# Reordering the opening of a fused decoder layer, its seam in halves, and one variance sum

### Which function is being tuned?

```python
x = x + ssm(layernorm(x))            # Mamba-2 style: in-projection, causal conv of 4 taps + silu,
                                     # dt = softplus, decayed sums over the past, gate, rms norm, out-projection
x = x + experts(layernorm(x), ids)   # 4 experts chosen by token id: silu(h @ G.T) * (h @ U.T) @ D
x = x + retention(layernorm(x))      # conv of 2 taps, q k v g, 16 heads, a choice of 2 by a router, linear
                                     # attention over the axis of 4, per-head layer norm, out-projection

# inside ssm
zxbcdt = x @ W_in.T
xBC = silu(causal_conv(zxbcdt[..., 512:1280], conv_w))
yz = y * (z * sigmoid(z))
yn = yz * rsqrt(mean(yz * yz, -1) + 1e-5) * norm_w
return yn @ W_out.T

# inside retention
mu, var = mean(o, -1), var(o, -1)
o = (o - mu) / sqrt(var + 1e-5)
```

### What does the change do?

The load of `lead` is issued ahead of batch 2. TensorE projects both first tiles of batches 0 and 1 before it turns batches 2 and 3, and two groups of fillers go. ScalarE takes the first taps in the new order. GpSimd normalises the second tile of batches 2 and 3. The seam is computed as tiles 0-1, 2 and 3 in a bank for each half; gate and addition go half by half, the last addition on GpSimd too, and ScalarE squares a half before it copies that half's turn. For head group 0 the squares enter the variance sum ahead of the epsilon term.

```diff
--- before.py
+++ after.py
@@ -51,8 +51,8 @@
 UNITS_FIRST = [m for m, _ in UNITS[:FIRST]]
 
 
-WARM_LOAD = (6, 2, 2)
-WARM_START, WARM_GATE, WARM_NORM, WARM_TURN, WARM_SCALE, WARM_ROUTE, WARM_HEADS = 12, (2, 1), 2, 2, 5, 2, (2, 2)
+WARM_LOAD = 6
+WARM_START, WARM_TURN_YZ, WARM_NORM, WARM_TURN, WARM_SCALE, WARM_ROUTE, WARM_HEADS = 12, 1, 2, 2, 5, 2, (2, 2)
 
 
 PAIR_AT = [sum(B - d for d in range(lag)) for lag in range(B)]
@@ -187,7 +187,7 @@
             "in_lead in_dt in_wx in_decay in_z in_cbm in_own in_out in_experts in_route in_heads in_last")
         pool_const, stats, var_log1, rstd_ready, hT_ps, hT_sb = sems(
             "pool_const stats var_log1 rstd_ready hT_ps hT_sb")
-        h_ready = sem("h_ready")
+        h_ready, h_pool_ready = sem("h_ready"), sem("h_pool_ready")
         dt_ps, u_ready, sp_act, dt_ready, dta_ready, scanned, w_exp, w_heads_ready, w_past_ps, dt_own_ps, dt_own_sb, ex_ps, \
             ex_sb, w_past_ready = sems(
             "dt_ps u_ready sp_act dt_ready dta_ready scanned w_exp w_heads_ready w_past_ps dt_own_ps dt_own_sb ex_ps ex_sb "
@@ -291,8 +291,8 @@
 
             load(flat(x_all[:, 0, :, :], "p c d"), t["x_past"][0], in_x[0])
             load(flat(x_all[:, 1, :, :], "p c d"), t["x_past"][1], in_x[1])
+            load(lead[:, :], t["lead"], in_lead)
             load(flat(x_all[:, 2, :, :], "p c d"), t["x_past"][2], in_x[2])
-            load(lead[:, :], t["lead"], in_lead)
             load(flat(x_all[:, 3, :, :], "p c d"), t["x_past"][3], in_x[3])
             load(flat(w_dt[:, :, :], "p k n"), t["w_dt"], in_dt)
             load(flat(w_x[:, 1:MB, :, :], "p m k n"), t["w_1"], in_wx)
@@ -323,6 +323,7 @@
 
                 pe.wait_ge(h_ready, b + 1)
                 if b >= 2:
+                    pe.wait_ge(h_pool_ready, b - 1)
                     pe.wait_ge(hT_sb, b - 1)
                 for c in range(C):
                     for kd in range(KD):
@@ -420,7 +421,7 @@
 
             pe.wait_ge(ident_ready, 1)
             transpose_h(0)
-            keep_warm(WARM_LOAD[0], FIRST_WARM_BANK)
+            keep_warm(WARM_LOAD, FIRST_WARM_BANK)
             transpose_h(1)
             pe.wait_ge(in_lead, 16)
             pe.wait_ge(hT_sb, 1)
@@ -428,10 +429,9 @@
             first_channels(1, 0)
             pe.wait_ge(hT_sb, 2)
             first_channels(0, 1)
+            first_channels(1, 1)
             transpose_h(2)
             transpose_h(3)
-            first_channels(1, 1)
-            keep_warm(WARM_LOAD[2], FIRST_WARM_BANK)
             step_sizes()
             pe.wait_ge(in_wx, 32)
             own_channels(0)
@@ -499,12 +499,13 @@
                                           xc[:, m, 2 * pair + i, c * P:c * P + ROWS[c]], ident[:, :])
                 mm.then_inc(past_tok_ps, 1)
 
-            def seam(done, bank, first_tile, tiles):
-
+            def seam(first_tile, tiles):
+
+                bank, at = SEAM_BANKS[first_tile // 2], first_tile % 2 * P
                 for c in range(C):
-                    pe.wait_ge(past_src_ready, done)
+                    pe.wait_ge(past_src_ready, past_units(UNITS.index((first_tile + tiles - 1, 1)) + 1))
                     for b in range(B):
-                        mm = pe.matmul(PS[b * OWN:(b + 1) * OWN, bank, 0:tiles * P], cb_past[0:ROWS[c], c, b * OWN:(b + 1) * OWN],
+                        mm = pe.matmul(PS[b * OWN:(b + 1) * OWN, bank, at:at + tiles * P], cb_past[0:ROWS[c], c, b * OWN:(b + 1) * OWN],
                                        past_src[0:ROWS[c], b // 2, c, b % 2, first_tile * P:(first_tile + tiles) * P],
                                        start=(c == 0), stop=(c == C - 1))
                 mm.then_inc(seam_ps, 1)
@@ -537,13 +538,15 @@
             past_by_token(9)
             pe.wait_ge(term_ready, 2)
             pe.wait_ge(cb_past_sb, 1 + C)
-            seam(past_units(len(UNITS)) - 1, SEAM_BANKS[0], 0, MZ - 1)
-            seam(past_units(len(UNITS)), SEAM_BANKS[1], MZ - 1, 1)
+            seam(0, 2)
+            seam(2, 1)
+            seam(3, 1)
 
 
             pe.wait_ge(past_taps[HALO], len(UNITS))
             for i in range(2):
-                keep_warm(WARM_GATE[i])
+                if i:
+                    keep_warm(WARM_TURN_YZ)
                 pe.wait_ge(yz_ready, i + 1)
                 for m in range(2 * i, 2 * i + 2):
                     mm = pe.transpose(PS[:, YZT_BANKS[i], m % 2 * P:(m % 2 + 1) * P], yz[:, m * P:(m + 1) * P], ident[:, :])
@@ -636,18 +639,21 @@
                                pairs(pv[:, 0, :, :], lag).rearrange("p n t -> p (n t)"), start=(lag == 0), stop=(lag == B - 1))
             mm.then_inc(o_ps, 1)
 
-            def variance(kd):
-                pe.matmul(PS[:, VAR_BANKS[kd], 0:P], heads_m[:, kd, :], eps_own[:, :], start=True, stop=False)
+            def squares_of_head(kd):
                 pe.wait_ge(sq3_ready, kd + 1)
-                pe.matmul(PS[:, VAR_BANKS[kd], 0:P], heads_m[:, KD, :], o_sq[:, kd, :], start=False, stop=True)\
-                  .then_inc(var_ps, 1)
+                return pe.matmul(PS[:, VAR_BANKS[kd], 0:P], heads_m[:, KD, :], o_sq[:, kd, :], start=(kd == 0), stop=(kd == 1))
+
+            def eps_of_head(kd):
+                return pe.matmul(PS[:, VAR_BANKS[kd], 0:P], heads_m[:, kd, :], eps_own[:, :], start=(kd == 1), stop=(kd == 0))
 
             pe.wait_ge(lag_sums, B - 1)
             pe.matmul(PS[:, O_BANKS[1], 0:P], route_m[:, KD, :], pairs(pv[:, 1, :, :], 0).rearrange("p n t -> p (n t)"),
                       start=True, stop=True).then_inc(o_ps, 1)
+            squares_of_head(0)
             pe.wait_ge(eps_ready, 1)
-            for kd in range(KD):
-                variance(kd)
+            eps_of_head(0).then_inc(var_ps, 1)
+            eps_of_head(1)
+            squares_of_head(1).then_inc(var_ps, 1)
             keep_warm(WARM_HEADS[0])
             for kd in range(KD):
                 pe.wait_ge(og_ready, kd + 1)
@@ -693,13 +699,12 @@
             turned(1)
             act.wait_ge(in_lead, 16)
             first_tap_of_first(0, 0)
+            first_tap_of_first(1, 0)
             deviation(3)
-            first_tap_of_first(1, 0)
             first_tap_of_first(0, 1)
+            first_tap_of_first(1, 1)
             turned(2)
             turned(3)
-            act.wait_ge(first_ps, 2 * FIRST)
-            first_tap_of_first(1, 1)
 
             def own_first_tap():
                 act.wait_ge(own_ps, 2)
@@ -806,13 +811,12 @@
                 act.activation(yz_sq[:, half_hid], yz[:, half_hid], ACT.Square, scale=float(HID) ** -0.5,
                                accum_out=ms[:, i:i + 1]).then_inc(sq_ready, 1)
 
-            squares(0)
             for i in range(2):
+                squares(i)
                 act.wait_ge(yzT_ps, i + 1)
                 act.activation(yzT[:, 2 * i:2 * i + 2, :],
                                PS[:, YZT_BANKS[i], 0:2 * P].rearrange("p (m t) -> p m t", t=P), ACT.Copy)\
                    .then_inc(yzT_sb, 1)
-            squares(1)
 
             act.wait_ge(x1_ready, 1)
             act.activation(x1_sq[:, :], x1[:, :], ACT.Square, scale=float(D) ** -0.5, accum_out=ms2[:, :]).then_inc(ms2_ready, 1)
@@ -883,9 +887,22 @@
             pool.memset(one_col[:, :], 1.0).then_inc(pool_const, 1)
             pool.memset(dta_from[:, :, PAST:], 0.0).then_inc(pool_const, 1)
             pool.memset(w_heads[:, :, PAST:], 0.0).then_inc(pool_const, 1)
-            for b in range(B):
+
+            def own_columns(b):
                 pool.wait_ge(hT_sb, b + 1)
                 pool.tensor_copy(hT_own[:, :, b * OWN:(b + 1) * OWN], hT[:, :, b, PAST:]).then_inc(hT_own_ready, 1)
+
+            def normalised(b):
+                pool.wait_ge(rstd_ready, b + 1)
+                pool.tensor_scalar(x_all[:, b, 1, :], x_all[:, b, 1, :], mv[:, b, 1, 0:1], rs[:, b, 1:2],
+                                   ALU.subtract, ALU.mult).then_inc(h_pool_ready, 1)
+
+            own_columns(0)
+            normalised(2)
+            own_columns(1)
+            normalised(3)
+            own_columns(2)
+            own_columns(3)
 
 
 
@@ -959,10 +976,14 @@
             pool.tensor_tensor(own_term[:, :], own_term[:, :], terms[:, NL - 1, :], ALU.add).then_inc(own_sum, 1)
             pool.wait_ge(own_sum, 2)
             pool.tensor_tensor(y_own[:, :], own_term[:, :], z[:, :], ALU.mult).then_inc(own_sum, 1)
-            for lv in range(NL - 1):
-                pool.wait_ge(own_sum, lv + 3)
-                pool.wait_ge(term_ready, lv + 2)
-                pool.tensor_tensor(y_own[:, :], y_own[:, :], terms[:, lv, :], ALU.add).then_inc(own_sum, 1)
+            pool.wait_ge(own_sum, 3)
+            pool.wait_ge(term_ready, 2)
+            pool.tensor_tensor(y_own[:, :], y_own[:, :], terms[:, 0, :], ALU.add).then_inc(own_sum, 1)
+            pool.wait_ge(own_sum, 4)
+            pool.wait_ge(term_ready, 3)
+            for half in range(2):
+                mine = slice(half * HID // 2, (half + 1) * HID // 2)
```

(30 more changed lines are left out.)

### What did one profiled run look like?

The page is one execution under the profiler, slowest core; times in us unless marked ns, Lnnn a source line. Parts: engine busy times, 40 slices in busy tenths (PEclk is TensorE's granted clock), DMA queues, the critical chain, the costliest instruction groups (busy, mean ns, idle before and its releaser), DMA issues.

```text
span 79.1 us, 1445 instructions; the slowest of 8 cores (77.7 to 79.1 us)
## 1 busy us (share of the span) xinstructions
PE 73.2 (93%) x512; PEld 54.2 (69%) x512; DVE 53.2 (67%) x143; ACT 41.7 (53%) x108; POOL 31.0 (39%) x53
## 2 busy tenths in 40 slices
PE   4999699999999999899999999998999999998960
PEld 4999597659447475534565344687998889985750
DVE  0166569989999992999989976704557170719440
ACT  5024448544668989844669891352221052468610
POOL 3000110104919939999999995212200030040000
PEclk9999999999999999999999999999999999999999
DMA  1989999899999751000000000000000000000002
GB/s 12 267 86 205 237 332 322 237 306 288 204 289 297 255 190 51 1 0 0 0 0 0 0 0 0 12 0 0 0 0 0 0 0 0 0 8 0 0 0 66
DMA packets 4135, 7.25 MB, mean 92 GB/s; under 512 B 416, under 2 KB 2208, under 8 KB 4000
## 3 DMA queue, kind: packets, MB, share of 16 engines
q1 hardware_dynamic: 3984, 7.10, 33.1%
q10 hardware_dynamic: 144, 0.07, 0.3%
HBM read 7.03 MB, written 0.13 MB: 90 GB/s over the span
## 4 chain that ended last, share of the span: by engine, by line
PE 60%; DVE 14%; DMA 10%; ACT 7%; issue 3%; SPq 2%; DVEq 0%
PE PS L391 10%; DMA x_all<-in_x_past 10%; DVE xc L1053 5%; PE PS L575 5%; PE PS L581 4%; PE PS L482 4%; PE PS L607 4%; PE PS L377 4%; PE PS L367 3%; PE PS L498 2%; PE PS L555 2%; PE PS L339 2%; PE PS L450 2%; SPq L287 2%; ACT xc L725 2%
## 5 line engine op out<-in xcount | busy, mean ns | idle before, releaser
L1053 DVE SCALAR_TENSOR_TENSOR xc<-PS,lead_sb,xc 128x446 f32<-128x446 f32 (+2 forms) x24 | 15.0, 672 | 1.5 <-ACT xc L667 1.4
L367 PE MATMUL PS<-ones 128*128 128x128 f32 x72 | 12.5, 328 | 1.1 <-DVE ones L989 1.1
L367 PEld LDWEIGHTS PS<-ones 128*128 128x128 f32 x72 | 11.6, 240 | 1.4 <-DVE ones L989 1.1
L391 PE MATMUL PS<-hT,w_x 128*128 128x448 f32 x24 | 10.3, 552 | 0.0
L725 ACT ACTIVATE xc<-xc 128x448 f32<-128x448 f32 x10 | 5.6, 572 | 3.4 <-DVE xc L1053 3.4
L940 POOL TENSOR_TENSOR src<-xsd,ex_slot 128x512 f32<-128x512 f32 x6 | 6.3, 1085 | 0.0
L498 PEld LDWEIGHTS PS<-ident_sb,xc 128*128 128x128 f32 (+1 forms) x32 | 3.6, 133 | 3.8 <-issue 2.0
L391 PEld LDWEIGHTS PS<-hT,w_x 128*128 128x128 f32 x24 | 4.1, 190 | 2.8 <-issue 2.6
L995 DVE BATCH_NORM_STATS2 st<-x_all 128x6 f32<-128x256 f32 x8 | 3.0, 416 | 4.1 <-DMA x_all<-in_x_past 4.1
L888 POOL COPY hT_own<-hT 128x64 f32<-128x64 f32 x4 | 0.9, 236 | 12.0 <-ACT hT L679 12.0
L1090 DVE TENSOR_TENSOR past_src<-PS,w_past 128x512 f32<-128x512 f32 x8 | 5.4, 681 | 0.3 <-PE PS L498 0.3
(11 more groups left out here) (195 smaller groups left out, 153.8 us busy)
## 6 DMA issues: line engine op xcount, KB each, us to landing
x_all<-in_x_past SPq DMA_DIRECT2D x4, 256.0 KB, 4.7
experts_w<-in_ctxT SPq DMA_DIRECT2D x1, 1024.0 KB, 16.0
w_z<-in_w_z SPq DMA_DIRECT2D x1, 512.0 KB, 10.4
w_out_sb<-in_w_out SPq DMA_DIRECT2D x1, 512.0 KB, 13.2
cb_m<-in_cb_masks SPq DMA_DIRECT2D x1, 448.0 KB, 8.8
w_x<-in_w SPq DMA_DIRECT2D x1, 384.0 KB, 7.6
lead_sb<-in_lead SPq DMA_DIRECT2D x1, 305.0 KB, 7.7
w_qk<-in_w_qk SPq DMA_DIRECT2D x1, 256.0 KB, 12.5
```

What stands on the lines that cost most here:

```text
L367: pe.matmul(PS[:, bank, 0:P], ones[:, :], ones[:, :], start=True, stop=True)
L391: mm = pe.matmul(unit_psum(n), w_tile(m, kd), hT[:, kd, 2 * pair:2 * pair + 2, 0:PAST], start=(kd == 0), stop=(kd == KD - 1))
L1053: dve.scalar_tensor_tensor(mine[:, :, tap:], unit_psum(n)[:, :, 0:PAST - tap], conv_w[:, m, HALO - tap:TAPS - tap], mine[:, :, tap:], ALU. ...
```

### How long did it take before?

| what | value |
|---|---|
| time, median of 3 runs | 80.16 us (80.14 to 80.53) |
| profiled execution | 80.87 us; span of its slowest core (core 3) 79.1 us |
| spans of the 8 cores | 77.7 to 79.1 us |
| busy share: TensorE, VectorE, ScalarE, GpSimd | 93%, 67%, 53%, 39% |
| chain that ended last | TensorE 60%, VectorE 14%, DMA 10%, ScalarE 7% |
| in that chain: projection L418, fillers L367 after it | 0.76 us, 0.44 us |
| deviation of one batch on ScalarE, logarithm L673 and exponential L675 | 0.30 us and 0.20 us |
| normalising one 128 x 256 tile on VectorE (L1003) | mean 407 ns |
| adding 128 x 512 on GpSimd (L965) | mean 1,274 ns |

### Did it help?

New time over old: 1.0061, so slower.

The kernel after took 80.78 us (median of 6 runs) against 80.20 us for the kernel before on the same chip; ratio 1.0061, 95% interval 1.0034 to 1.0089, which is about 0.5 us (0.27 to 0.71). I had forecast 79.7 us. One of the six runs took 88.34 us, with cores 6 and 7 at a granted clock of 0.86; the ratio and its interval leave it out, and the median without it is 80.73 us.

A forecast was written before the change was run, and what follows sets the result against it. The prediction took a short serial chain to bound the kernel at three places: opening, seam and variance. From 80.16 us, +0.3 for the opening, -0.55 for the seam and -0.2 for the variance gave about 79.7 us, range 79.1 to 80.5.

The forecast's parts named there:

- 0.3 us less on VectorE: Opening: normalising second tiles on GpSimd saves 0.3 us on VectorE, which no longer binds there.
- The rest of the opening: From batch 2's landing to the step sizes: gains nothing or loses up to 0.5 us, likeliest a loss of 0.3.
- a series of 5.5 us: ScalarE after batch 2 lands: statistics wait 1.0, two deviations 0.5 each, three copies 1.9, four first taps 1.6 us.
- taking a projection and fillers out from behind the turns: Opening, TensorE: removes 0.76 and 0.44 us; alone, step sizes could start near 14.3, 0.55 us earlier.
- The other term is the landing: Opening: batch 2's input, now loaded behind the weights, expected by bytes at 9.4 to 9.9 us.
- a start of the step sizes at 14.81 us: Opening of the kernel before: TensorE begins the step sizes at 14.81 us, after batch 3's late input.
- The forecast start of 14.9 to 15.4 us: End of the opening: when TensorE starts the step sizes after the change, following ScalarE's 5.5 us in series.
- The seam: Seam: VectorE gates two tiles at 49.3 us; second turns start near 50.95 instead of 51.50, minus 0.55 us.
- The variance: Variance: one matmul of two leaves the path before the first logarithm at 74.32 us, minus 0.2 us.

### Why was the prediction wrong?

**The main cause, missed.** The change moved the second tiles of batches 2 and 3 to GpSimd. The prediction counted that as 0.3 us less on VectorE and gave GpSimd's own tile no price. It took 1.23 to 1.36 us, where VectorE needs 0.41 for its tile, and the turns of batch 3 waited for it. With these tiles alone back on VectorE the kernel took 79.83 us against 80.06 for the kernel before (ratio 0.997), while the whole change stood at 80.78 against 80.20 (1.006). The stretch from batch 2's statistics (VectorE's first work on that batch) to the step sizes (TensorE's first matmuls behind the turns) fell from 6.13 to 5.55 us, and TensorE passes that start through to the end: 63.7 us from there to the end of the span in both kernels.

**Why the tile is slow.** Alone on its engine, with VectorE idle, GpSimd took 1.23 us to subtract a column and multiply 256 columns, and 0.55 us to multiply twice. With only that word changed in the real kernel (the mean then not subtracted in those tiles) the stretch was 5.55 us again and the time 0.4% below the kernel before, without an interval. Contention with VectorE is only a small part: 0.1 us on GpSimd's tile. The kernel before has a GpSimd scaling of 512 columns that took only 0.695 us, but that one multiplies by a column and does not subtract.

**The rest of the opening: right in the main, two terms off.** The prediction said that ScalarE keeps batch 2's deviation ahead of batch 1's copy, that a series of 5.5 us runs from batch 2's landing, and that taking a projection and fillers out from behind the turns would therefore gain nothing. ScalarE did so: on the latest core batch 1's turns ended at 9.11 us, but ScalarE, idle since 8.10, copied them only at 10.54, behind that deviation. With the tiles on VectorE the stretch measured 5.55 us on every core (5.54 to 5.57), against 5.39 in the old order, so nothing was gained. That 5.55 meets 5.5 so closely is in part luck: ScalarE waited 0.31 us in it for TensorE's last first-tile projection, which the series did not have, and its three copies took 1.67 us, not 1.9. The other term is the landing. The prediction put it at 9.4 to 9.9 us by counting bytes; its statistics started at 8.1 to 9.1 us, so it had landed by then. Undoing the load order alone left the step sizes at 14.58 instead of 14.60, and the kernel at 80.44 against 80.06, still slower than before.

**The reference core, and luck.** The prediction measured against a start of the step sizes at 14.81 us. That was the latest core of an execution of 80.87 us, 0.7 above the median, held by a late batch 3; the median of the cores was 13.94. Against one core the opening seems to lose 0.36 us, against the median 0.66. The forecast start of 14.9 to 15.4 us holds the 15.17 measured on the latest core, but only because two errors cancelled there: the landing was forecast 0.3 to 0.8 us too late (batch 2's statistics started at 9.10 on that core), and GpSimd's tile, worth 0.58 us in the stretch, was missing.

**The seam: right direction, size too large.** Gating two tiles early was to bring the second turns forward by 0.55 us. Measured was -0.12 (first product to second turns, 3.31 and 3.19 us on core 0), and -0.25 up to the turns of x1, the layer's stream after its first sublayer. The first gate did start 0.43 us earlier after the first product (1.21 us instead of 1.64). But gate, add, gate, add on VectorE now last 1.93 us from end to end instead of 1.62: the gate of the last tile had 128 columns and has 256, and every addition comes directly behind its own gate and waits 0.1 us for it, where a gate of another tile stood between before.

**The variance: right.** Taking one of two matmuls off the path before the first logarithm was forecast at -0.2 us and measured -0.22. With the old opening, the seam by halves and this order together the kernel took 79.71 us against 80.06.

Against the kernel before, the opening was forecast at +0.3 us and its stretch measured +0.74; the seam was forecast at -0.55 and measured -0.25. Summed over stretches: GpSimd's tile +0.58, the new order +0.16, seam -0.25, variance -0.22, together +0.27 us of a measured 0.5 (0.27 to 0.71). The rest was not traced to a cause. The late landing of batch 2 may be part of it: undoing the load order alone took the ratio to the kernel before from 1.0061 to 1.0044, with overlapping intervals.

### What carries over to other kernels?

Before part of an elementwise step goes to a helper engine, find a duration for exactly that form there, with its operations and not only its shape; the two halves end when the slower ends. Regrouping dependent steps can let the first start earlier and still lengthen the line, if each step then waits for the one just before it; count the whole line. When the profiled execution is slower than the median, read the stage on all cores before measuring a change against it.

### What was not expected of the hardware?

- On GpSimd, 128 x 256 float32: subtract a per-partition column and multiply by a second, 1.23 us; multiply by both, 0.55 us. With a constant as the second factor 1.14 and 0.47 us.
- VectorE's tile of 128 x 256 (0.41 us alone) took 0.60 or 0.61 us when GpSimd's had started 0.09 us before it, whether GpSimd's lasted 1.23 or 0.55 us. It took 0.38 us when it began 0.38 us into GpSimd's 1.23 us. When VectorE was first, GpSimd's tile took 1.35 instead of 1.23 us (0.69 instead of 0.55 in the multiplying form), with VectorE's tile and then its first taps beside it.
- The loss has no fixed size. In the run with five extra scalings on GpSimd, single VectorE tiles beside the last two of them took up to 0.79 us (core 5, beside a multiplying form). What decides between 0.38 and 0.79 was not tried.
